# Expert outputs of two pairs in one store

**Profile.** The page is one execution under the profiler, slowest core; times in us unless marked ns, Lnnn a source line. Parts: engine busy times, 40 slices in busy tenths (PEclk is TensorE's granted clock), DMA queues, the critical chain, the costliest instruction groups (busy, mean ns, idle before and its releaser), DMA issues.

```text
span 1533.2 us, 23689 instructions
## 1 busy us (share of the span) xinstructions
PE 1346.9 (88%) x7270; PEld 1166.2 (76%) x7270; DVE 883.5 (58%) x2124; ACT 699.2 (46%) x1154; POOL 955.5 (62%) x1001
## 2 busy tenths in 40 slices
PE   5877999999988689989989999977795999999993
PEld 5766888888876577768777777766684888888883
DVE  5763522464647777776767776665655622364544
ACT  4333444444443365555555565544242444444430
POOL 3578608755737387786758677732477817773746
PEclk9997999999999799999999999988897999999997
DMA  9935747777852101000000000020724657786733
GB/s 360 404 140 176 236 163 257 260 267 233 270 191 93 45 10 33 15 29 15 29 16 28 16 26 29 1 90 1 288 87 148 231 182 245 256 269 227 262 128 125
DMA packets 90242, 225.42 MB, mean 147 GB/s; under 512 B 16640, under 2 KB 28928, under 8 KB 89216
## 3 DMA queue, kind: packets, MB, share of 16 engines
q1 hardware_dynamic: 65536, 156.64, 29.0%
q0 software_dynamic: 24576, 67.14, 13.4%
HBM read 114.67 MB, written 109.05 MB: 146 GB/s over the span
## 4 chain that ended last, share of the span: by engine, by line
PE 53%; DVE 14%; POOL 12%; issue 12%; DMA 4%; ACT 4%; POOLq 0%; DVEq 0%; ACTq 0%; SPq 0%; another core or an unknown queue 0%
PE ps L966 15%; PE ps L995 9%; POOL xg L422 5%; PE ps L934 5%; PE ps L971 4%; PE ps L1893 3%; PE ps L1894 3%; PE ps L1895 3%; DVE at_xs L1699 3%; DMA f_gbuf<-yg,f_rows 3%; POOL f_gbuf L451 2%; PE ps L979 2%; PE ps L1952 2%; DVE f_xin L741 2%; PE ps L1943 1%
## 5 line engine op out<-in xcount | busy, mean ns | idle before, releaser
L451 POOL DMA_INDIRECT f_gbuf<-yg,f_rows x256 | 268.4, 1048 | 156.3 <-DMA yg<-f_yo 79.2
L422 POOL DMA_INDIRECT xg<-f_xn,f_rows x256 | 254.3, 993 | 168.9 <-DMA f_xq<-xg 78.5
L966 PE MATMUL ps<-f_wgu,f_xT 128*128 x1408 | 336.7, 382 | 1.1 <-ACT f_xT L495 1.1
L966 PEld LDWEIGHTS ps<-f_wgu,f_xT 128*128 128x128 f32 x1408 | 256.4, 192 | 29.3 <-issue 1.2
L715 DVE TENSOR_TENSOR f_h<-ps,f_sg 128x256 f32<-128x256 f32 x176 | 74.6, 424 | 234.6 <-ACT f_sg L508 234.1
L995 PE MATMUL ps<-f_wd,f_hT 128*128 x704 | 181.7, 380 | 6.1 <-DVE f_hT L723 6.0
L495 ACT COPY f_xT<-ps 128x512 f32<-128x512 f32 x232 | 135.9, 586 | 111.6 <-PE ps L934 100.1
L508 ACT ACTIVATE f_sg<-ps 128x256 f32<-128x256 f32 x176 | 67.6, 384 | 205.1 <-PE ps L966 205.1
L995 PEld LDWEIGHTS ps<-f_wd,f_hT 128*128 128x128 f32 x704 | 132.9, 190 | 27.7 <-issue 10.0
L741 DVE SCALAR_TENSOR_TENSOR f_xin<-f_gbuf,f_w,f_xin 128x256 f32<-128x256 f32 x256 | 125.4, 490 | 48.2 <-DMA f_gbuf<-yg,f_rows 41.3
L518 ACT COPY f_yo<-ps 128x512 f32<-128x512 f32 x176 | 103.3, 587 | 93.0 <-PE ps L995 93.0
(11 more groups left out here) (228 smaller groups left out, 2652.9 us busy)
## 6 DMA issues: line engine op xcount, KB each, us to landing
f_xq<-xg SPq DMA_DIRECT2D x88, 512.0 KB, 4.4
yg<-f_yo SPq DMA_DIRECT2D x176, 256.0 KB, 2.6
xg<-f_gbuf SPq DMA_DIRECT2D x32, 512.0 KB, 11.9
f_wgu<-in_gate_up SPq DMA_DIRECT2D x4, 1280.0 KB, 15.1
f_xin<-in_x SPq DMA_DIRECT2D x8, 512.0 KB, 7.1
xg<-f_xn,f_rows POOLq DMA_INDIRECT x256, 3.4
f_gbuf<-yg,f_rows POOLq DMA_INDIRECT x256, 4.0
x<-f_xin SPq DMA_DIRECT2D x8, 512.0 KB, 3.7
```

The source lines that it names most:

```text
L422: G.indirect_dma_start(xg[g], bass.IndirectOffsetOnAxis(ap=rows[g][:, b, k:k + 1], axis=0), xn[:, SUB * TILE0[g] + b, :], None, bounds_che ...
L451: G.indirect_dma_start(gbuf[:, n % GBUF, k, :], None, yg[g], bass.IndirectOffsetOnAxis(ap=rows[g][:, b, k:k + 1], axis=0), bounds_check=2 ...
L966: last = T.matmul(gu_ps[:, j % 2, s * 2 * P:(s + 1) * 2 * P], x_of(k, s, d), weight(wgu[:, :, d, :], experts[s]), start=(d == 0), stop=(d ...
```

**Starting point.**

| what | value |
|---|---|
| median of 3 runs | 1532.49 us |
| the profiled execution, its own time | 1534.96 us |
| its span in the trace | 1533.2 us |
| mean granted TensorE clock | 0.951 |
| PE busy | 1346.9 us (88%) |
| POOL (GpSimd) busy | 955.5 us (62%) |
| DMA, hardware queue q1 | 65536 packets, 156.64 MB, 29.0% of 16 engines' span |
| stores `yg<-f_yo` | 176 |
| POOL idle before gathers (L451), ended by DMA `yg<-f_yo` | 79.2 us, 4 times |
| ACT idle before the copy to `yo` (L518), ended by PE | 93.0 us, 176 times |
| last links of the chain of waits | GpSimd gathers from 1514.39, a gather's landing (3.02 us) at 1524.93, four combines |

**Computes.**

```python
def _moe_forward(hidden_states, ...):
    x = hidden_states.reshape(-1, H)
    tidx, tw = _route(x, router_weight, e_bias)   # 4 of 16 experts per token
    g = jnp.einsum('th,eih->tei', x, gate_w)
    u = jnp.einsum('th,eih->tei', x, up_w)
    h = jax.nn.silu(g) * u
    yo = jnp.einsum('tei,ehi->teh', h, down_w)
    combine = jnp.zeros((T, E), tw.dtype).at[jnp.arange(T)[:, None], tidx].add(tw)
    routed = jnp.einsum('te,teh->th', combine, yo)
    shared = _mlp(hidden_states.reshape(-1, H), sh_gate_w, sh_up_w, sh_down_w)
    return (routed + shared).reshape(orig_shape)
...
x = x + 0.5 * _L0_ffn_ref(_layernorm(x), ...)
x = x + _L0_attn_ref(_layernorm(x), ...)
x = x + 0.5 * _L0_ffn_ref(_layernorm(x), ...)
```

**Modification.** A store now takes the outputs of an even and the following odd pair, two neighbouring `yo` buffers, to the whole quad of `yg` after the odd pair: 512 KB, 4 KB per partition. The semaphores of the stores are two instead of four, and waits count stores of two pairs. On SyncE the even pair's step holds only the load of a quad, no longer a store ahead of it. In the expressions below `n` is the pair's number in the layer.

```diff
-    yo_stored = sems("yo_stored", YO)
+    yo_stored = sems("yo_stored", YO // 2)
...
         def store_y(g, i):
             n = routed_before(g) + i
             sp.wait_ge(y_out, n + 1)
-            sp.dma_start(yg_v[g][i // 2][:, 2 * (i % 2):2 * (i % 2) + 2, :],
-                         yo[:, n % YO, :].rearrange("p (s d) -> p s d", s=2)).then_inc(yo_stored[n % YO], 16)
+            sp.dma_start(yg_v[g][i // 2].rearrange("p s d -> p (s d)"),
+                         yo[:, (n - 1) % YO:(n - 1) % YO + 2, :].rearrange("p n c -> p (n c)")).then_inc(yo_stored[n % YO // 2], 16)
...
         for g in range(2):
             for i in range(RP[g]):
-                store_y(g, i)
-                if i % 2 == 0:
+                if i % 2:
+                    store_y(g, i)
+                else:
                     if XQ + i // 2 < RP[g] // 2:
                         load_quad(g, XQ + i // 2)
                     else:
...
         for i in range(RP[2]):
-            store_y(2, i)
-            if i % 2 == 0 and XQ + i // 2 < RP[2] // 2:
+            if i % 2:
+                store_y(2, i)
+            elif XQ + i // 2 < RP[2] // 2:
                 load_quad(2, XQ + i // 2)
...
         def gather_group(g):
-            upto = routed_before(g + 1)
-            for s in range(YO):
-                pool.wait_ge(yo_stored[s], 16 * len(range(s, upto, YO)))
+            upto = routed_before(g + 1) // 2
+            for s in range(YO // 2):
+                pool.wait_ge(yo_stored[s], 16 * len(range(s, upto, YO // 2)))
...
             if n >= YO:
-                act.wait_ge(yo_stored[n % YO], 16 * (n // YO))
+                act.wait_ge(yo_stored[n % YO // 2], 16 * (n // YO))
```

More of the change, by code:

```diff
@@ L1738, in vector @@
         yield
-        for n in range(YO):
-            dve.wait_ge(first["yo_stored"][n], 16 * len(range(n, sum(RP), YO)))
+        for n in range(YO // 2):
+            dve.wait_ge(first["yo_stored"][n], 16 * len(range(n, sum(RP) // 2, YO // 2)))
         rest_of_w(0)
```

**Estimate beforehand.** The prediction took TensorE's routed pairs, about 3.25 us each, as the bound. Later last stores summed to 1.7 + 0.4 + 1.1 = 3.2 us, forecast as 2.7 us more: 1535.2 us, range 1531.6 to 1539.0.

**Outcome.** The edit hardly moved the run time (+0.37%).

The changed kernel takes 1539.91 us (median of 21 runs, 1536.35 to 1547.29) beside 1534.43 us for the kernel before in the same comparison (21 runs, 1531.16 to 1539.62). The ratio is 1.0037, with a 95% interval from 1.0025 to 1.0048: slower by 5.5 us. The profiled execution has a span of 1537.2 us beside 1533.2 us, so the two traces differ by 4.0 us.

A forecast was written before the change was run, and what follows sets the result against it.

The forecast's parts named there:

- What lies on the path is the last store of a group: End of a group: GpSimd gathers only once all stores landed; the last, now 512 KB, lands later, 3.2 us in sum.
- 1.7 + 0.4 + 1.1 us: Later landing of a group's last store: first layer 1.7, second layer 0.4, last group of the second layer 1.1 us.
- The 3.7 us of the sum: Landing time taken for a 512 KB store, against 2.01 and 3.33 us for the last 256 KB stores.
- The 1.1 us at the end: Second layer's last group: store landing in 3.7 instead of 2.6 us adds 1.1 us, since gathers nearly fill GpSimd.
- 19 pairs lost nothing: First layer, after the 2.01 us store: 19 pairs from 351.03 to 412.86, about 3.25 us each, undisturbed.
- 23 pairs lost 1.9 us: Second layer, behind the 3.33 us store: 23 pairs took 76.77 us, 1.9 us over 23 times 3.254.
- Some comes back as longer gathers behind larger stores: Remainder after the 3.2 us sum: some absorbed by waits on combined tiles, some returned by longer gathers; 2.7 us forecast.
- Loads are issued up to one pair earlier and that gains nothing: Loads of token quads on SyncE: issued earlier, but already four quads ahead, so no gain.
- The steady part costs nothing: Steady pairs: the output buffer stays free enough, with the needed store issued 9.7 us earlier and about 5 us slack.
- The way to the other side: Freer DMA engines land gathers sooner, the second layer's 1.9 us stall vanishes: 1530.8 us; faster by over 0.2% had 0.07.

The follow-up runs named there:

- the second measurement of the change: Changed kernel with each 512 KB store's access pattern written as two runs of 2 KB, against the kernel before: 1539.93 us beside 1534.68, ratio 1.0032.

**Why the direction was right and the size wrong.**

The forecast was 1535.2 us, 2.7 us more, in a range up to 1539.0; measured were 1539.91 us, 5.5 us over the 1534.43 us of the kernel before in the same comparison (ratio 1.0037, 1.0025 to 1.0048). The forecast had added its 2.7 us to 1532.49 us, the median of the first three runs, 1.9 us below the 21 runs of the comparison. With 5.5 us on top of 1532.49 the time would have been 1538.0, inside the range: that it came out above the range is in part this base, but the step itself is twice the forecast one. Slower by over 0.2% was given a chance of 0.43, less than the 0.50 for within 0.2%, and it came.

**The main cause.** The change puts a 512 KB store and a 512 KB load on the DMA engines 0.36 us apart, every 6.5 us, where before 256 KB and 512 KB went together and another 256 KB a pair later. In the last group of a layer this costs time: there GpSimd's gathers of the group before, which VectorE must combine, run beside the pairs, and TensorE already lost 3.4 and 5.3 us to them in the kernel before. In the changed kernel it lost 5.9 and 6.5 us, 3.7 of the 4.0 us between the two traces. In the first layer these are waits for VectorE, 4.6 us instead of 1.5, behind gathers such as one of 6.91 us that was issued 0.57 us after a 512 KB store. In the second layer the waits did not grow (4.3 us instead of 4.5), but behind one of 3.13 us the granted clock was 0.50 (1.2 GHz) for two microseconds, which cost about 1.7 us. Two runs place the cause. With stores merged in the groups ahead of the last one only, the kernel took 1535.05 us beside 1534.72 (1.0002, 0.9989 to 1.0016). With all stores merged and only the load moved half-way between two of them, it took 1537.82 us beside 1534.72 (1.0012, 0.9998 to 1.0027), and its last groups lost 8.3 us together beside 8.7 before and 12.4 with the change. That the late gathers are what carries the cost is read from the traces and not shown by a run: in the last groups gathers landed after 4.1 us in the median before, 4.1 and 3.9 us after, and the kernel before has single ones of up to 6.4 us.

**"What lies on the path is the last store of a group": wrong.** This was the step that failed: 1.7 + 0.4 + 1.1 us were put on stores of 512 KB that land later at the end of a group, and nothing by name on the gathers beside the pairs. The chain of waits did pass through the last store of group 1, and the two 512 KB stores there did release GpSimd later, but by little. In the first layer GpSimd was released 2.68 us after the store's issue (353.86 to 356.54) where the smaller store had landed after 2.01, in the second 3.41 us (1400.49 to 1403.90) where it was 3.33. That is 0.7 + 0.1 us, not 1.7 + 0.4. The 3.7 us of the sum were those of another 512 KB store, of `xin`; a run with the very packets of the change has 3.2 us as the median of the merged stores. Putting the last two pairs of every group back into stores of 256 KB left 1539.16 us beside 1534.72 (1.0030, 1.0009 to 1.0051). A chain that passes through a row shows that the row matters, not that a change to it will be the main effect.

**The 1.1 us at the end: not there.** From the last pairs to the end the two traces keep their distance: matmuls at 1480.44 and 1484.29 are 3.9 us apart, the last gathers at 1524.93 and 1528.89 are 4.0. GpSimd is nearly full there, but on the chain it also waits for a buffer that a combine frees (1510.48, 1514.32 in the changed kernel), and no more than 0.1 us was added.

**"19 pairs lost nothing" in the first layer and "23 pairs lost 1.9 us" in the second: miscounted.** The two stretches of the last groups hold 18 and 22 steps from pair to pair, of 3.2475 us each, and the kernel before lost 3.4 and 5.3 us in them. The forecast so took for undisturbed what was already held up by gathers and combines. The conclusion drawn from it, that slack in the last group is about nil, was right in spite of the count: the difference between the two layers, 1.9 us, stays the same.

**"Some comes back as longer gathers behind larger stores": right, and it had no price.** This stood in the forecast as a remainder; the last groups, where gathers run beside the pairs, hold 3.7 of the 4.0 us, and the last stores account for at most 0.8 of them.

**"Loads are issued up to one pair earlier and that gains nothing": true, and the wrong question.** What mattered was not when a load's data are needed but beside what it runs. With stores of 256 KB as before and only the load moved from behind the even pair's store to behind the odd pair's, the kernel took 1537.24 us beside 1534.72 (1.0014, 1.0003 to 1.0025); with the load just ahead of the even pair's store, 1534.70 beside 1534.68 (1.0001, 0.9987 to 1.0015).

**The steady part costs nothing: right.** 31 of a layer's 44 stores merged, all of them ahead of the last group, left the time as it was (the 1.0002 above).

**The way to the other side, fewer and larger packets that free the DMA engines: not seen.** The store's and load's queue has 52864 packets instead of 65536, and its busy share is 28.9% instead of 29.0%.

**What stays open.** Three things changed together in the last group: the store is one issue of 512 KB, the even pair's half leaves a pair later, and the load stands behind the odd pair instead of the even one. Moving the load alone gave 1.0014, and moving it back, with the merged store kept, gave 1.0012; so a part of the cost may lie in the moment of the load and not in the heap it forms with the store. No run issued two stores of 256 KB directly one after the other, so whether one large issue costs more than two halves at the same moment isn't known. How far the effects add is not settled either: the intervals of 1.0012 and 1.0014 are wide. Rows of 4 KB aren't the reason: one store of 512 KB made of 2 KB rows (88833 packets instead of 77569) took 1541.46 us beside 1533.79 (1.0051, 1.0036 to 1.0066). The Trainium skill's page "DMA: Bandwidth & Descriptors", section "Queues, rings and completion order", says that each DMA engine takes turns between its queues packet by packet, a packet there being several rows and not the single row that the profile counts. No run here shows the length of such turns; shorter rows, at least, brought the gathers no gain. The same section says that a transfer's semaphore write lands only after all earlier writes of that DMA engine, across its queues. That would hold a gather's completion behind a large store, but no run here shows it.

**What to carry to other kernels.**

Merging two stores halves the issues, but it also doubles what goes onto the DMA engines at one moment, and it shifts what is issued next to it: look at which load then stands directly behind, and at who else uses the engines in those microseconds. Here another stream, the gathers that pace the combines, shares the engines without slack; merging lost 0.37%, about two thirds of which went away when the load was issued at another moment. Price such a change by what the bounding engine loses from step to step in that stretch, counted against its undisturbed step, not by the store's own landing, and look at the granted clock behind the waits as well. Where nothing waits for the stream, merging was free and also brought nothing. An edit that reorders issues in a program changes their times only where the engine must wait between them: read the issue times in the trace before the run is taken for the experiment that was meant.

**What was not expected of the hardware.**

- With stores of 256 KB, the place of the 512 KB load alone moved the time: behind the odd pair's store 1.0014 (1.0003 to 1.0025), just ahead of the even pair's 1.0001 (0.9987 to 1.0015).
- The granted clock fell to 0.50 (1.2 GHz) for about two microseconds after TensorE had stood still for 1.17 and, a pair later, 3.13 us, and at the same place after 2.25 us in the second measurement of the change. It stayed at 1.00 after a wait of 2.78 us in the kernel before and of 3.66 us with the load half-way between the stores, so the length of the last wait alone does not decide it.
- An access pattern of two neighbouring 2 KB runs per partition on both sides left as 4 KB rows (77569 packets, the merged count); only buffers that do not touch gave 2 KB rows (88833).
- The last 512 KB store of a group took only 0.7 and 0.1 us longer to release GpSimd than the 256 KB one took to land, counted from its issue.
